# A graph and expert layer: edge counting in padded groups of 256 slots, copied out of PSUM by ScalarE, behind four heads of features

**Trace summary.** One profiled execution on the slowest core, in us unless ns is written; L12 is line 12 of the kernel. 1 busy time (PEld: TensorE's weight loads), 2 busy tenths in 40 slices (PEclk: granted clock), 3 DMA queues, 4 the chain that ended last, 5 costly groups with the idle time before them and its releaser, 6 DMA issues.

```text
span 3975.6 us, 40852 instructions
## 1 busy us (share of the span) xinstructions
PE 3352.6 (84%) x15249; PEld 2745.8 (69%) x15249; DVE 1777.2 (45%) x2482; ACT 1049.8 (26%) x1518; POOL 1161.6 (29%) x638
## 2 busy tenths in 40 slices
PE   3867777469999999998896997499998999899775
PEld 3866666357777888884543554488887999899764
DVE  6338888789887666645231001411112111211301
ACT  1211111245555565543100111212112112222011
POOL 5851111056766766750001001133111011111000
PEclk9988998779999999999897998699998999999867
DMA  5322221423323333320204333311001110111136
GB/s 202 101 83 73 64 64 40 165 74 106 106 94 104 102 109 104 104 89 36 72 0 153 127 130 99 111 54 54 29 13 61 42 49 28 53 53 49 60 123 220
DMA packets 190567, 337.86 MB, mean 85 GB/s; under 512 B 22004, under 2 KB 122672, under 8 KB 189528
## 3 DMA queue, kind: packets, MB, share of 16 engines
q1 hardware_dynamic: 127960, 282.54, 20.8%
q10 hardware_dynamic: 54272, 36.18, 2.9%
q0 software_dynamic: 8192, 17.32, 1.3%
HBM read 266.07 MB, written 71.55 MB: 85 GB/s over the span
## 4 chain that ended last, share of the span: by engine, by line
PE 61%; DVE 13%; issue 9%; POOL 7%; ACT 4%; DMA 3%; DVEq 2%; ACTq 0%; SPq 0%; POOLq 0%
PE psum L837 26%; PE psum L812 16%; PE psum L1050 4%; POOL slots L681 4%; DVE junk L1646 3%; PE psum L914 2%; PE psum L915 2%; PE psum L916 2%; PE psum L1002 2%; POOL RWl L769 1%; DVE PMf L1673 1%; DVEq L1607 1%; PE psum L861 1%; DVE dots_junk L1576 1%; PE psum L988 1%
## 5 line engine op out<-in xcount | busy, mean ns | idle before, releaser
L769 POOL TENSOR_TENSOR RWl<-RWr,RWh 128x768 fp32r<-128x768 f32 (+1 forms) x80 | 153.8, 1925 | 802.8 <-ACT RWh L1388 802.6
L837 PE MATMUL psum<-RWh,YTl 128*128 128x384 f32 (+1 forms) x1120 | 386.4, 345 | 0.0
L837 PE MATMUL psum<-RWl,YTh 128*128 128x384 f32 (+1 forms) x1120 | 386.3, 345 | 0.0
L837 PE MATMUL psum<-RWh,YTh 128*128 128x384 f32 (+1 forms) x1120 | 386.3, 345 | 0.0
L812 PE MATMUL psum<-AF,HHt 128*128 128x512 f32 x960 | 374.4, 390 | 0.0
L812 PE MATMUL psum<-AF,HLt 128*128 128x512 f32 x960 | 373.9, 389 | 0.0
L693 POOL TENSOR_TENSOR HBl<-HBr,HBh 128x1024 fp32r<-128x1024 f32 x96 | 241.8, 2519 | 389.9 <-ACT HBh L1233 389.9
L837 PE MATMUL psum<-W1h,XTh 128*128 128x384 f32 x768 | 284.2, 370 | 38.8 <-POOL W1l L677 25.9
L837 PE MATMUL psum<-PMh,HBh 128*128 128x512 f32 x768 | 306.0, 398 | 8.2 <-DVE PMl L1685 8.2
L837 PE MATMUL psum<-PMl,HBh 128*128 128x512 f32 x768 | 299.8, 390 | 0.0
L837 PE MATMUL psum<-PMh,HBl 128*128 128x512 f32 x768 | 299.8, 390 | 0.0
(11 more groups left out here) (290 smaller groups left out, 6690.3 us busy)
## 6 DMA issues: line engine op xcount, KB each, us to landing
HBr<-hs_d SPq DMA_DIRECT2D x96, 512.0 KB, 3.5
W2r<-in_L_gnn_W_dram SPq DMA_DIRECT2D x96, 384.0 KB, 3.3
EW<-in_L_ffn_w_dram SPq DMA_DIRECT2D x24, 1152.0 KB, 9.4
hs_d<-HS ACTq DMA_DIRECT2D x64, 384.0 KB, 2.8
W1r<-in_L_gnn_W_dram SPq DMA_DIRECT2D x16, 1152.0 KB, 6.0
AR<-adj_d SPq DMA_DIRECT2D x18, 1024.0 KB, 5.9
GW<-in_L_ffn_w_dram SPq DMA_DIRECT2D x16, 1152.0 KB, 7.7
RWr<-in_L_gnn_w_rel_dram SPq DMA_DIRECT2D x39, 384.0 KB, 3.0
```

The source lines that it names most:

```text
L769: pool.tensor_tensor(RWl[:, k, 0:fo], RWr[:, k % 2, 0:fo], RWh[:, k, 0:fo].bitcast(fp32), SUB).then_inc(s_rwl, 1)
L837: mm = pe.matmul(o_, l, r, start=(j == 0), stop=(j == n - 1))
```

**Starting point.**

- time, median of 3 runs: 3972.92 us (3972.55 to 3973.95)
- profiled execution, its own time: 3977.54 us
- span in the profile, mean granted TensorE clock: 3975.6 us, 0.92
- TensorE (PE) matmul busy: 3352.6 us, 84%
- VectorE (DVE) busy: 1777.2 us, 45%
- ScalarE (ACT) busy: 1049.8 us, 26%
- GpSimd (POOL) busy: 1161.6 us, 29%
- first feature matmul: at 79.5 us
- landing of the last scatter: at 253 us
- end of the last add and of the last dots: at 738.0 us and 742.6 us
- maxima of head 0, first and last: 762.5 us to 778.1 us
- maxima of head 1, first and last: 807.8 us to 821.7 us
- first matmuls of the aggregation: at 827.1 us

**Task.**

```python
x = x + gat(layernorm(x), W1, a_src1, ..., edge_index)      # 8 heads, then 1
x = x + experts(layernorm(x), ...)                          # 8 experts, top 2
x = x + rgcn(layernorm(x), node_type, edge_index, edge_type, ...)  # 3 relations, 3 layers
x = x + experts1(layernorm(x), ...)

def gat_layer(x, W, a_s, a_d, b, edge_index, concat):
    h = (x @ W).reshape(n, H, C)                  # 1024 x 8 x 768
    src, dst = edge_index
    alpha_s = jnp.einsum('nhc,hc->nh', h, a_s)
    alpha_d = jnp.einsum('nhc,hc->nh', h, a_d)
    e = jax.nn.leaky_relu(alpha_s[src] + alpha_d[dst], 0.2)
    m = jax.ops.segment_max(e, dst, num_segments=n)
    e = jnp.exp(e - m[dst])
    denom = jax.ops.segment_sum(e, dst, num_segments=n)
    out = jax.ops.segment_sum(h[src] * (e / denom[dst])[:, :, None], dst, num_segments=n)
    return out + b
```

**Patch.**

- Buckets are padded to multiples of 256 slots, so there are 92 groups of two chunks (184 chunks) in place of 160 chunks. TensorE sums the two chunks of a group in PSUM.
- ScalarE copies each group's 128x1024 sum from PSUM to a 16-bit buffer (PC, three of them), and VectorE adds this piece to A_r.
- S1 and D1 have four buffers in place of two.
- Four heads of features (FREE = 4) precede the counting in place of three; the 92 groups are spread over heads 4 to 7, 23 to a head.
- VectorE computes the low halves W1l, apart from the two of head 0, which stay with GpSimd and now stand ahead of the scatters. The two high halves of head 0 stand ahead of ScalarE's square root.
- The front is written out without hardware loops on every engine.
- The clearing of A_r comes behind the XTl subtractions. The stores of zeros into the dispatch buffers leave the front and go to the second half of the aggregation.
- The mask is built and turned in two halves; the maxima of head 1 come right behind those of head 0, with a source row buffer of their own.

```diff
-    NCH = EC + NBK
+    NG = EC // 2 + NBK
+    NCH = 2 * NG
...
-        D1 = cut("D1", 44544, [2, N], bf16)
-        S1 = cut("S1", 45568, [2, P], bf16)
-        iotah = cut("iotah", 45696, [N], fp16)
-        recf = cut("recf", 46208, [2, NCH + 2])
-        bk = cut("bk", 46536, [10, NBK + 1])
-        bki = cut("bki", 46792, [NBK], i32)
-        boff = cut("boff", 46816, [NCH])
-        boffi = cut("boffi", 46976, [NCH], i32)
-        o = 47136
-        edges = cut("edges", o, [3, EC], i32)
-        ework = cut("ework", o + 408, [4, EC], i32)
-        dots_junk = cut("dots_junk", o, [D])
-        keyf = cut("keyf", o + 952, [EC])
-        slotf = cut("slotf", o + 1088, [EC])
-        code = cut("code", o + 1224, [EC], i32)
-        sloti = cut("sloti", o + 1360, [3, EC], i32)
-        row = cut("row", o + 1768, [EC], i32)
-        empty = cut("empty", o + 1904, [NCH], i32)
-        recs = cut("recs", o + 2064, [3, NCH], i32)
-        a_bc = cut("a_bc", 49680, [2, D])
+        D1 = cut("D1", 44544, [4, N], bf16)
+        S1 = cut("S1", 46592, [4, P], bf16)
+        iotah = cut("iotah", 46848, [N], fp16)
+        recf = cut("recf", 47360, [2, NCH])
+        PC = cut("PC", 47728, [3, N], u16)
...
-        LOWS = (24, 30, 62, 82, 102, 122)
+        FREE = 4
+        PER = NG // (H1 - FREE)
+        assert PER * (H1 - FREE) == NG
+
+        def groups_at(i, j):
+
+            if i < FREE:
+                return range(0)
+            return range((i - FREE) * PER + j * PER // 16, (i - FREE) * PER + (j + 1) * PER // 16)
...
-            sp.wait_ge(s_empty, 2)
-            for buf in (disp0_d, disp1_d):
-                rows = buf.rearrange("(n p) d -> n p d", p=P)
-                for n in range(rows.shape[0]):
-                    sp.dma_start(rows[n], zero).then_inc(s_zero, 16)
...
-            def feature_loads(i):
+                    sp.dma_start(rows_v[i, 0:NT, b, :], TS[32 * b:32 * b + NT, :]).then_inc(s_row_st, 16)
+            for i in range(1, H1):
                 for hf in range(2):
 
-                    sp.wait_ge(s_w1l, i * 2 + (hf - 1))
+                    sp.wait_ge(s_w1l, i * 2 + hf - 1)
                     load_w1(i, hf)
+                if i == FREE:
+                    sp.wait_ge(s_scat, 16 * EC)
+                    sp.dma_start(recs[:, 0, :], slots.rearrange("(p c) o -> p (c o)", p=P)).then_inc(s_recs, 16)
                 sp.wait_ge(s_dot, i * NT)
                 load_a(i)
                 store_sources(i - 1)
-            feature_loads(1)
-            feature_loads(2)
-            sp.wait_ge(s_scat, 16 * EC)
-            sp.dma_start(recs[:, 0, :], slots.rearrange("(p c) o -> p (c o)", p=P)).then_inc(s_recs, 16)
-            with sp.Fori(3, H1) as i:
-                feature_loads(i)
-
-            sp.wait_ge(s_added, NCH + 2)
+
+            sp.wait_ge(s_added, NG + 2)
             for r in range(R):
                 sp.dma_start(adj_d[r], A_r[:, r * NT * N:(r + 1) * NT * N]).then_inc(s_spill, 16)
...
             sp.dma_start(mk_d, MK.rearrange("p t n -> p (t n)")).then_inc(s_mk_st, 16)
+            sp.wait_ge(s_srow, 16)
+            load_sources(1)
             for i in range(2):
-                sp.wait_ge(s_mx, i + 1)
-                load_sources(i + 1)
                 store_rows(i)
+                if i:
+                    load_sources(2)
...
+                    if u >= H1 and n - NI // 2 < len(zeros):
+                        sp.wait_ge(s_empty, 2)
+                        sp.dma_start(zeros[n - NI // 2].rearrange("p (h c) -> p h c", h=2), zero.unsqueeze(1).to_broadcast([P, 2, HD])).then_inc(s_zero, 16)
...
-            def low_half(i, hf):
-                pool.wait_ge(s_w1h, i * 2 + (hf + 1))
+            for hf in range(2):
+                pool.wait_ge(s_w1h, hf + 1)
                 pool.tensor_tensor(W1l[:, hf], W1r[:, hf], W1h[:, hf].bitcast(fp32), SUB).then_inc(s_w1l, 1)
             pool.wait_ge(s_row, 1)
             pool.wait_ge(s_pre, 16)
             for c in range(EC):
                 pool.indirect_dma_start(slots, bass.IndirectOffsetOnAxis(ap=row[:, c:c + 1], axis=0),
                                         code[:, c:c + 1], None).then_inc(s_scat, 16)
-                if c in LOWS:
-                    n = LOWS.index(c)
-                    low_half(n // 2, n % 2)
-            with pool.Fori(3, H1) as i:
-                for hf in range(2):
-                    low_half(i, hf)
...
+            pool.wait_ge(s_mk_mm, 8)
+            pool.memset(zero, 0.0).then_inc(s_empty, 1)
...
-            def h_group(i, g, first=False):
+            def h_group(i, g):
                 hf, t = g // NT, g % NT
                 if t == 0:
                     pe.wait_ge(s_w1l, i * 2 + (hf + 1))
-                if g >= 4 or not first:
+                if i or g >= 4:
                     pe.wait_ge(s_h_ev, i * 16 + (g - 3))
                 ts = slice(t * P, (t + 1) * P)
                 products(bank(4 + g % 4, HD), [(XTh[:, k, ts], XTl[:, k, ts], W1h[:, hf, k, :], W1l[:, hf, k, :]) for k in range(KD)], s_h_mm)
 
+            def pairs(g):
+
+                pe.wait_ge(s_hot, 2 * g + 2)
+                if g >= 2:
+                    pe.wait_ge(s_piece, g - 1)
+                for h in range(2):
+                    for c in (2 * g, 2 * g + 1):
+                        mm = pe.matmul(bank(2 * (g % 2) + h), S1[:, c % 4, :], D1[:, c % 4, 512 * h:512 * h + 512], start=(c == 2 * g), stop=(c == 2 * g + 1))
+                mm.then_inc(s_pair, 1)
             pe.wait_ge(s_xt_ev, 12)
-            for i in range(3):
-                for g in range(16):
-                    h_group(i, g, i == 0)
-
-
-            def pair(c, par):
-                pe.wait_ge(s_hot, c + 1)
-
-                pe.wait_ge(s_added, c + 1)
-                for h in range(2):
-                    mm = pe.matmul(bank(2 * par + h), S1[:, par, :], D1[:, par, 512 * h:512 * h + 512], start=True, stop=True)
-                mm.then_inc(s_pair, 1)
             pe.wait_ge(s_b1_ev, 1)
-            with pe.Fori(0, H1 - 3) as i:
+            for i in range(H1):
                 for j in range(16):
-                    for par in range(2):
-                        pair(i * 32 + (2 * j + par), par)
-                    h_group(i + 3, j)
-
-            pe.wait_ge(s_mn, 1)
-            pe.wait_ge(s_added, NCH + 2)
-            for j in range(NT):
-                if j >= 4:
-                    pe.wait_ge(s_mk_ev, j - 3)
-                for t in range(NT):
-                    mm = pe.transpose(psum[:, j % 4, :].bitcast(bf16)[:, t * P:(t + 1) * P], MN[:, t, j * P:(j + 1) * P], identb[:, :])
+                    for g in groups_at(i, j):
+                        pairs(g)
+                    h_group(i, j)
+
+            pe.wait_ge(s_piece, NG)
+            for m in range(8):
+                a, j = m // 4, m % 4 * 2
+                if a == 0:
+                    pe.wait_ge(s_mn, 1)
+                else:
+                    pe.wait_ge(s_mn, 2)
+                if m >= 4:
+                    pe.wait_ge(s_mk_ev, m - 3)
+                for jj in range(2):
+                    for t in range(4):
+                        mm = pe.transpose(psum[:, m % 4, :].bitcast(bf16)[:, (4 * jj + t) * P:(4 * jj + t + 1) * P], MN[:, 4 * a + t, (j + jj) * P:(j + jj + 1) * P], identb[:, :])
                 mm.then_inc(s_mk_mm, 1)
             pe.wait_ge(s_mk_ev, NT)
...
+            def high_half(i, hf):
+
+                act.wait_ge((s_w1a, s_w1b)[hf], i * 16 + 16)
+                if i:
+                    act.wait_ge(s_h_mm, i * 16 + (hf - 1) * 8)
+                act.activation(W1h[:, hf], W1r[:, hf], ACT.Copy).then_inc(s_w1h, 1)
+            high_half(0, 0)
+            high_half(0, 1)
             act.wait_ge(s_var, 1)
             act.activation(rstd[:, :], rstd[:, :], ACT.Sqrt).then_inc(s_std, 1)
-
-            def high_half(i, hf, reuse=True):
-
-                act.wait_ge((s_w1a, s_w1b)[hf], i * 16 + 16)
-                if reuse:
-                    act.wait_ge(s_h_mm, i * 16 + (hf - 1) * 8)
-                act.activation(W1h[:, hf], W1r[:, hf], ACT.Copy).then_inc(s_w1h, 1)
-            high_half(0, 0, False)
-            high_half(0, 1, False)
             act.wait_ge(s_tot, 3)
             act.activation(b1c[:, :], psum[:, 2, 0:(H1 + 2) * KD], ACT.Copy).then_inc(s_b1_ev, 1)
             for g in range(2 * KD):
@@ -1185,28 +1189,30 @@
                 act.wait_ge(s_xt_mm, g + 1)
                 act.activation(XTh[:, k, hf * NH:(hf + 1) * NH], bank(4 + g % 4), ACT.Copy).then_inc(s_xt_hi, 1)
 
-            def features(i, first=False, last=False):
-                for g in range(16):
-                    hf, t = g // NT, g % NT
-                    act.wait_ge(s_h_mm, i * 16 + g + 1)
-                    if not first and hf == 0:
+            for i in range(H1):
+                for j in range(16):
+                    hf, t = j // NT, j % NT
+                    for g in groups_at(i, j):
```

(192 more changed lines are left out.)

21 lines of the change are left out of this document (5 added, 16 removed).

**Estimate beforehand.** VectorE was taken to pace the loop of heads 3 to 7. Adds ending earlier save 178 us, the halved mask 2, the maxima some 10: 190 off 3973 gives 3783; predicted 3785 us, range 3755 to 3835.

**Effect.** New time over old: 0.9485, so faster.

| | before | after |
|---|---|---|
| time, median | 3973.4 us (3972.6 to 3976.7) | 3769.7 us (3766.8 to 3770.9) |
| ratio | | 0.9485, 95% interval 0.9468 to 0.9501 |
| span in the profile, mean granted clock | 3975.6 us, 0.92 | 3768.4 us, 0.94 |
| first feature matmul at | 79.5 us | 68.5 us |
| first add to A_r at | 290.4 us | 272.7 us |

The spans of the two profiled executions differ by 207.2 us (the medians by 203.7). Of these, 196.8 lie ahead of the aggregation and about 11 in the first layer's experts, whose code did not change.

The account below looks back on a forecast made before the run.

Parts of the forecast that it names:

- Features begin near 69 us, since the clearing of A_r leaves their path; four heads end near 267: Start of the front: features begin near 69 us instead of 79.5; four heads at 49 us end near 267.
- The scatters are off the path, done near 225 us: Scatters beside the feature heads: no longer interrupted by ten-odd microseconds of low halves at a time, they end near 225.
- Two even engines, 69 us of TensorE and 67 of VectorE, so 73 us a head: Four heads with 23 groups each: nearly even engines, taken as 73 us a head; adds end near 560 instead of 738.
- The halved mask and the moved maxima of head 1 give 12 us: Behind the adds: the halved mask gives 2 us, head 1's maxima moved into VectorE's idle wait some 10.
- The later stages stay: Stages behind the front: claimed to stay as they were, with no saving counted there.
- VectorE's work sets the pace of the kernel before: Loop of heads 3 to 7 before: VectorE, 86% busy, sets the pace at about 92 us a head, 1.7 a chunk.
- The rival: Counting stage: trip TensorE, ScalarE, VectorE and back not overlapped, 5.5 us a group, time about 3995; chance of slower 0.03.

**Why the prediction was right, and where its steps were off.**

The prediction was 3785 us, a saving of 190 us by its sum, and 3769.7 us were measured, 203.7 less than before. Its main cause holds: the stage where features and edge counting run side by side was held up by VectorE, and the change hands the pace to TensorE. In that stage TensorE went from 76% to 98.6% busy, at granted clock 1.00 instead of 0.91, its waits for one-hots fell from 100 to 3 us, and the aggregation behind it began at 630.3 instead of 827.1 us. These 196.8 us are nearly the whole gain; some 11 us more came in the experts behind it. What filled VectorE's 92.5 us a head was not its work alone, as the prediction had it: some 20 us of them were the turn of its hardware loop, stops beside GpSimd's low halves and waits for TensorE. And one of the smaller terms came out right by errors that cancelled.

Step by step:

- **Features begin near 69 us, since the clearing of A_r leaves their path; four heads end near 267.** They began at 68.5 us, and the codes were read for the one-hots at 267.8 us. The first number is right partly by luck. Moving the clearing away is worth 13 us. The computation of the buckets' offsets, which moved with it, is worth 8 us more and was not counted. Against that, GpSimd's two low halves of head 0, now ahead of the scatters, held VectorE up for 9.7 us, which was not counted either. Two instructions that took 0.18 us each before are now as long as this (VectorE, then GpSimd, kernel after):

```profile
18.54 5.08 DVE L1524 SCALAR_TENSOR_TENSOR bk<-bk 128x24 f32<-128x24 f32 x1
23.65 4.95 DVE L1526 TENSOR_SCALAR bk<-bk 128x24 f32<-128x24 f32 x1
```

```profile
18.52 10.04 POOL L682 TENSOR_TENSOR W1l<-W1r,W1h 128x2304 fp32r<-128x2304 f32 x2 [15.59 <-ACT W1h L1180]
```

- **The scatters are off the path, done near 225 us.** The codes were read back at 244 us. The low halves took them 5 us at a time, six times, and not ten-odd. Taking these out saved 30 us, but the first scatter was issued at 43.1 instead of 33.4 us, behind the 9.7 us above, and the 136 scatters then took 199 us, 12 more than those of the kernel before without its low halves. They were still ahead of the need. With three heads ahead instead of four TensorE stood still for 23.6 us and the aggregation began 23.5 us later: the fourth head is what hides the scatters.
- **Two even engines, 69 us of TensorE and 67 of VectorE, so 73 us a head.** A head took 71.5 us (from 350.1 to 421.5 us and to 493.0 us in the chain); TensorE was busy for 70.5 of them and VectorE for 61. The last add came at 553 instead of 560 us. VectorE was over-counted by 6 us a head: an add was put at 0.8 us, and its step was 0.61. TensorE was under-counted: 512 columns at the rate of 171 ns for 384 are 0.23 us and not 0.21.
- **The halved mask and the moved maxima of head 1 give 12 us.** From the last add to the aggregation it took 91.4 us before and 77.1 after, 14.3 less. Right.
- **The later stages stay.** This step was wrong by some 11 us, the larger part of the miss: the experts of the first layer took 295.6 instead of 307.0 us with unchanged code and a mean granted clock of 0.95 instead of 0.92.
- **VectorE's work sets the pace of the kernel before.** This was incomplete. A head of its loop took 92.5 us, but 32 chunks at 1.7 us, the dots and the small operations are only some 72 us. The 20 us without a name were the turn of the hardware loop (5 to 6 us), GpSimd's two low halves (a record of VectorE beside each grew by 4 to 5 us) and VectorE's own waits for TensorE (34 us in five heads). With the loop alone written out, the kernel before took 3953.5 us, and its aggregation began 23.6 us earlier (5.4 us for each of four turns and 2 us outside the adds). With the low halves then also on VectorE it took 3906.9 us, 46.5 us earlier again. The number survived because the time after was summed afresh and not by subtraction, and because the change happened to take these causes away too.
- **The rival was that the trip from TensorE over ScalarE and VectorE and back is not overlapped and costs 5.5 us a group, which would give 3995 us.** As sized it did not come, since two groups of two chunks are prepared ahead. But it was the right danger: groups of one chunk, with everything else of the change kept, took 3833.6 us (aggregation 62.5 us later), with no engine more than some 85% busy. Preparing four of these single chunks ahead instead of two took 3794.0 us.

What each part of the change is worth, by undoing it alone: summing two chunks in PSUM 62.5 us at the start of the aggregation, low halves on VectorE 35.3, ScalarE's copies 31.5, the fourth head 23.5. Put into the kernel before (its loop written out), the low halves gave 46.5 us and the copies 14.3. The copies are worth half as much there; in that kernel VectorE waited for copies (64.2 us from 300 to 560 us), ScalarE for products and TensorE for one-hots (46.1 us), and single chunks were prepared two ahead. So the parts depend on one another, and these figures may not be added up. Loads explain the adds from PSUM (31.5 us, where 23 to 33 were expected), and not the single chunks: with these the stretch of the adds grew by 61.1 us, and preparing four chunks ahead instead of two, with the same work, gave 33.7 of them back: that part is the look-ahead. The last 27.4 us were not taken apart; with four single chunks prepared ahead TensorE still waits 29.0 us for ScalarE's copies between 300 and 560 us, which suggests the two halves of PSUM that the copies must empty. Not tried alone: the clearing of A_r behind the XTl subtractions, the order of GpSimd's first two low halves, the stores of zeros, and the order of the mask and maxima. Nor is it shown how much TensorE's higher clock gave by itself.

**What to carry to other kernels.**

When an engine looks 86% busy, check what its records hold: here a dot of 0.95 us was 5.88 us long because another engine held VectorE off, and the loop's turn stood between the records as idle time that waited for nothing. Such a meeting can also be moved by a change instead of removed: two low halves put ahead of the scatters held up the edge sorting for 9.7 us. When work is moved from one engine to a chain of three, count the trip round the chain and how many units of work are prepared ahead of it, not only the load of each engine; larger units raise the look-ahead, here at the price of 24 more chunks. Before taking a new number from "before minus the saving", sum the stage afresh from step times, as unnamed waits may go with the change.

**What the runs showed of the hardware.**

**A turn of a hardware loop cost VectorE 5 to 6 us.** Its idle time there waited for nothing that the profile shows, and writing the loop out on VectorE and TensorE gave 5.4 us for each turn. The Trainium skill, in "Runtime: NRT & Kernel Launch", section "Instruction fetch mechanics", says that a taken branch to a target outside the fetched pages forces a DMA fetch before execution goes on. The trace agrees: in each of the four gaps one packet of the instruction queue is moved, 3.0 to 3.7 us after VectorE's last instruction began (at the third turn between 567.0 and 567.5 us, after an instruction begun at 563.99). For which engine it is fetched the profile does not say.

**GpSimd's low halves held off even small instructions of VectorE until they ended.** Beside low halves of 5.1 us, operations of 0.18 us on 128x24 elements lasted 5.08 and 4.95 us, one-hots of 0.25 us up to 5.12, dots of 0.95 us up to 5.98. These show as long records and so as busy time.

**The same experts' code took 295.6 to 307.1 us in ten kernels that differ only ahead of it.** The time goes with the mean granted clock of the stretch, first before, then after:

```profile
2141.70:2448.70 307.00, 288.18 (x953) 177.96 (x954) 11.22 (x23) 48.14 (x107) 0.00 (x0) 0.92 0.33 117
```

```profile
1946.50:2242.10 295.60, 277.98 (x954) 172.32 (x954) 11.22 (x23) 48.22 (x107) 0.00 (x0) 0.95 0.34 121
```

These clocks are means over the two levels, 1.2 and 2.4 GHz. In the kernel before the clock fell to the lower level for some 7 us at each of the seven experts from the second to the eighth, after TensorE had been idle for 0.7 to 1.5 us of the 5.5 us before. In the kernel after this came at the first three of them and for half as long at the fourth, and no more in the rest of the stretch, although TensorE was idle there by as much (4.60 us busy of 5.50 ahead of the second line below, 4.84 of 5.50 at the second expert of the kernel before). The start of the seventh expert in the kernel before, then of the sixth in the kernel after, windows with the clock as third number from the end:

```profile
2385.50:2392.50 7.00, 6.79 (x15) 4.49 (x16) 0.00 (x0) 0.08 (x1) 0.00 (x0) 0.57 1.05 401
```

```profile
2146.00:2153.00 7.00, 6.39 (x25) 4.44 (x26) 0.00 (x0) 0.94 (x3) 0.00 (x0) 1.00 1.06 399
```

In three of the other kernels the clock was 0.92 (304.4 to 307.1 us), in three 0.94 (298.1 to 298.4 us), in two 0.95 (295.7 and 295.9 us). What decides it stayed open; it is no property of the front alone, and a comparison of kernels by total time carries these 11 us with it.
